# Moving dense pieces of a graph layer ahead of the edge counts, by three places in TensorE's order

## The chip, the cores and the metric

The kernel runs on one core of one Trainium2 chip. The metric is the device time of one launch in microseconds (us). The time of the kernel before is the median of three runs; one more execution was taken with the hardware profiler, and all rows below are from that one.

## What is computed

Four residual layers run on a graph of 1250 nodes with 512 features and 21250 directed edges. The change touches the first layer alone, and there its first half:

```python
# first layer (two graph convolutions, the first is shown)
z = layernorm(x)                                  # 1250 x 512
summed = segment_sum(z[src], dst)                 # adjacency counts times z
mean = summed / max(degree, 1)
h = relu(mean @ Wl0.T + bl0 + z @ Wr0.T)
# the kernel computes mean @ Wl0.T as (counts @ (z @ Wl0.T)) / degree
...
# then a second convolution, a product-key expert layer, a GIN layer, and attention
```

## The kernel before

The edges are sorted by destination and cut into 34 groups of 625 (`GROUPS`; five columns of 125, `PER`). VectorE turns each group into one-hot matrices (`onehots(n)`, L1111 to L1114), TensorE multiplies them into counts for a window of 46 destination nodes (`count(b)`, five matmuls on L1548 and five on L1551), and VectorE adds the window to the adjacency matrix in SBUF (`add_window(n)`, L1128). There are two buffers for the one-hots and two PSUM banks for the counts, so `onehots(n + 2)` stands behind `add_window(n)` on VectorE.

Beside this the dense half runs. The nodes are cut into 10 tiles of 125 rows (`TILES`). For each, ScalarE normalises the rows (`ln1(t)`, L806 to L816, with two one-column operations on GpSimd, L625 and L628), TensorE transposes them (`ln1_transposed`, L1557), ScalarE copies the transposes out (L822), and TensorE forms the two products: z @ Wl0.T from `wA` (L1583) and z @ Wr0.T from `wB` (L1594, then the bias on L1561). This work is cut into 40 pieces, four to a tile: piece 4t and 4t + 1 are the halves of the first product, 4t + 2 and 4t + 3 those of the second. The transposes of tile t + 1 are the last thing in piece 4t + 1; those of tile 0 stand in piece 0. ScalarE rounds the first product to fp16 (`neighbour_high`, L826), and VectorE takes the rest (`neighbour_low`, L1120). ScalarE's order is written out by hand: `ln1(0)`, `ln1_cols(0)`, `ln1(1)`, then for each t `neighbour_high(t)`, `ln1_cols(t + 1)`, `ln1(t + 2)`, `own_rows(t)` (L830), with its share of the fp16 casts of the adjacency matrix (`cast_counts`) before `own_rows(8)`.

TensorE's order in this stage is one list: count 0, count 1, then count n followed by piece n - 2, up to count 33 and piece 31, then pieces 32 to 39, with 20 matmuls of one column for the degrees (L1622) between pieces 35 and 36. Behind them come ten tiles of counts times features (L1709, L1714), which need the casts of the adjacency matrix and every `neighbour_low`.

The inputs are loaded by the SyncE queue in a fixed order: edges, three biases, rows of x for tiles 0 and 1 (`x_first`), `wA`; then, behind two waits for the biases, nine small bias copies, `wB`, the rows of x for tiles 2 to 9 (`x_in`, L488), and the weights of later stages. None of these waits for TensorE. `ln1(2)` waits for `x_in`.

Of the kernel before, what the change touches and what calls it, by code (L numbers as in the profile page):

```python
# [24 lines left out]
TILES = NODES // ROWS  # L25
# [4 lines left out]
GROUPS = EDGES // (EROWS * PER)  # L30
# [4 lines left out]
KEY_W = TILES * WIN  # L35
TILE_MULT, TILE_SHIFT = 8389, 20
ZERO_ACT, ZERO_DVE = 6, 3
DENSE_AT = 2
REM_WINDOW = 8
REM_GROUP = 2 + REM_WINDOW * WINDOWS  # L40
HEADS, DKEY, KEYS, TOPK = 8, 32, 256, 16
# [24 lines left out]
def build(nc, a, out):  # L66

    ctx = ExitStack()
    with ctx:
# [1003 lines left out]
        def _(v):  # L1073
# [34 lines left out]
            def onehots(n):  # L1108
                b = n % 2
                for j in range(PER):  # L1110
                    nc.vector.tensor_scalar(oh_key[:, b, j, :], iota_k, key_c[:, n, j:j + 1], None, ALU.is_equal)  # L1111
                nc.vector.tensor_tensor(oh_row[:, b, :, :], iota_b.unsqueeze(1).broadcast_to([EROWS, PER, 128]),
                                        node_c[:, n, :].unsqueeze(2).broadcast_to([EROWS, PER, 128]), ALU.is_equal)
                nc.vector.tensor_tensor(oh_dst[:, b, :, :], iota_w.unsqueeze(1).broadcast_to([EROWS, PER, WIN]),  # L1114
                                        rel_c[:, n, :].unsqueeze(2).broadcast_to([EROWS, PER, WIN]),
                                        ALU.is_equal).then_inc(adj_onehot, 1)

            def neighbour_low(t):
                v.wait_ge(z_high, t + 1)
                nc.vector.tensor_tensor(xA[0:ROWS, t, 1, :], psZ[t % 2], xA[0:ROWS, t, 0, :], ALU.subtract  # L1120
                                        ).then_inc(z_low, 1)

            def add_window(n):
                v.wait_ge(adj_counted, n + 1)
                v.wait_ge(adj_added, n + FREE)
                first = v.value_load(basei[0:1, n:n + 1], min_val=0, max_val=NODES - 1)
                w = adj[:, :, ds(first, WIN)]
                nc.vector.tensor_tensor(w, w, psAdj[n % 2], ALU.add).then_inc(adj_added, 1)  # L1128
# [11 lines left out]
            for n in range(GROUPS):  # L1140
                add_window(n)
                if n + 2 < GROUPS:
                    onehots(n + 2)
                piece = n - 1 - DENSE_AT
                if piece >= 0 and piece % 4 == 1:
                    neighbour_low(piece // 4)
            in_loop = (GROUPS - DENSE_AT - 2) // 4 + (1 if (GROUPS - DENSE_AT - 2) % 4 >= 1 else 0)
            for t in range(in_loop, TILES - 2):
                neighbour_low(t)


            v.wait_ge(adj_added, GROUPS + FREE)
# [1 line left out]
            with v.If(spread == 1):  # L1154
# [11 lines left out]
                with v.Fori(0, GROUPS) as gi:  # L1166
# [6 lines left out]
                    with v.Fori(0, WINDOWS) as wi:  # L1173

                        n = 3 + gi * REM_GROUP + 2 + REM_WINDOW * wi
# [355 lines left out]
        def _(pe):  # L1531
# [13 lines left out]
            def count(b):  # L1545

                for j in range(PER):
                    mm(psAdj[b][:, 0:TILES, :].rearrange("p s w -> p (s w)"), oh_row[:, b, j, :], oh_key[:, b, j, :],  # L1548
                       start=j == 0, stop=j == PER - 1)
                for j in range(PER):  # L1550
                    last = mm(psAdj[b][:, TILES, :], ones_b[0:EROWS, :], oh_dst[:, b, j, :],  # L1551
                              start=j == 0, stop=j == PER - 1)
                return last
# [6 lines left out]
            def bias(o, i, stop):  # L1560
                return mm(o, ones_b[0:65, 0:ROWS], biases[:, i, :], start=False, stop=stop)  # L1561

            def ln1_transposed(t):
                pe.wait_ge(ln1_act, 5 * t + 5)
                if t >= 1:
                    pe.wait_ge(z_cols, t)
                transpose4(psLn, norm_x[0:ROWS, :]).then_inc(z_tr, 1)

            def dense_piece(i):

                t, part = i // 4, i % 4
                x = x_cols[t % 2]
                fs = (0, 1) if part % 2 == 0 else (2, 3)
                if i == 0:
                    ln1_transposed(0)
                    pe.wait_ge(sage0_in, 16)
                if part < 2:
                    if part == 0:
                        pe.wait_ge(z_cols, t + 1)
                        if t >= 2:  # L1580
                            pe.wait_ge(z_low, t - 1)
                    for f in fs:
                        last = mm(psZ[t % 2], x[:, f, :], wA[:, f, :], start=f == 0, stop=f == FC - 1)  # L1583
                    if part == 1:
                        last.then_inc(z_dense, 1)
                        if t + 1 < TILES:
                            ln1_transposed(t + 1)
                else:
                    if i == 2:
                        pe.wait_ge(sage0_own_in, 16)  # L1590
                    if part == 2 and t >= 2:
                        pe.wait_ge(r_kept, t - 1)
                    for f in fs:
                        mm(psR[t % 2], x[:, f, :], wB[:, f, :], start=f == 0, stop=False)  # L1594
                    if part == 3:
                        pe.wait_ge(bias_set, 16 * 9)
                        bias(psR[t % 2], 0, True).then_inc(r_dense, 1)

            for n in range(GROUPS):
                pe.wait_ge(adj_onehot, n + 1)  # L1600
                count(n % 2).then_inc(adj_counted, 1)
                if n >= DENSE_AT:
                    dense_piece(n - DENSE_AT)
            in_loop = GROUPS - DENSE_AT
            dense_piece(in_loop)
            pe.wait_ge(adj_added, GROUPS + FREE)
            spread = pe.value_load(flagi[0:1, 0:1], min_val=0, max_val=1)
# [95 lines left out]
            for t in range(TILES):  # L1703
# [9 lines left out]
                k, i = terms[-1]  # L1713
# [321 lines left out]
```

## Time and profile before

| quantity | value |
|---|---|
| time, median of 3 runs | 1079.97 us (1079.84 to 1080.82) |
| time of the profiled execution | 1081.54 us |
| its span, first to last instruction | 1079.7 us |
| TensorE matmul busy | 1001.3 us, 93% of the span |
| VectorE busy | 682.6 us, 63% |
| ScalarE busy | 451.6 us, 42% |
| first stage (counts and dense pieces), end of its last matmul | 147.17 us |

The span is what lies between the first and last instruction; the time holds some 1.8 us more. Times in the rows are counted from the start of the span. In a row of the timeline the second number is the time from the first start to the last end of a merged group, and neighbouring matmuls overlap a little in it; the chain of waits counts each stretch once.

### The profile page before, as it was taken

The numbers are of one execution on the slowest core, as the hardware profiler recorded it, in microseconds if no ns is written. First come the engines' busy times: TensorE is split into PE (matmuls) and PEld (weight loads), VectorE is DVE, ScalarE is ACT, GpSimd is POOL, SyncE is SP. The second block draws the span as 40 slices with busy tenths as digits, with TensorE's granted clock in tenths as the row PEclk, the third lists the DMA queues.
The fourth block names the chain that finished last, engine by engine and source line by source line (L and its number), as shares of the span: only waits on it lengthen the run. The fifth ranks groups of instructions, "written<-read, shape, count | busy, mean of one in ns | idle before, by whom it ended". The sixth has DMA issues, their size and how long they took to land.

```text
span 1079.7 us, 21674 instructions
## 1 busy us (share of the span) xinstructions
PE 1001.3 (93%) x7404; PEld 707.2 (66%) x7404; DVE 682.6 (63%) x1951; ACT 451.6 (42%) x1033; POOL 201.5 (19%) x342
## 2 busy tenths in 40 slices
PE   2999999898999999898899789998999999999997
PEld 1444456666666666587778545546787777877775
DVE  7899835179999999990132354405576655766563
ACT  4433431023555555554221133315555455554552
POOL 2100000025666666654000100000000000000000
PEclk9999999999999999999999979999999999999999
DMA  5600020000000000220000044100000000000000
GB/s 139 158 1 1 1 60 2 11 11 11 11 9 9 9 9 9 78 75 2 1 2 2 0 123 90 33 16 1 2 10 9 9 9 0 9 9 9 9 0 20
DMA packets 23399, 26.29 MB, mean 24 GB/s; under 512 B 7746, under 2 KB 14146, under 8 KB 23340
## 3 DMA queue, kind: packets, MB, share of 16 engines
q1 hardware_dynamic: 23340, 25.48, 8.7%
q8 instruction: 40, 0.66, 0.3%
q14 instruction: 19, 0.16, 0.0%
HBM read 19.06 MB, written 2.56 MB: 20 GB/s over the span
## 4 chain that ended last, share of the span: by engine, by line
PE 60%; DVE 24%; issue 6%; ACT 4%; DMA 3%; POOL 1%; DVEq 1%; SPq 1%; ACTq 0%; POOLq 0%
PE ps L1689 10%; PE ps L1982 7%; PE ps L1899 6%; PE ps L1967 6%; DVE i L1312 5%; PE ps L1696 4%; PE ps L1709 4%; PE ps L1942 4%; DVE work L1342 4%; DVE v L1310 4%; PE ps L1594 3%; PE ps L1943 3%; DVE z L1340 3%; PE ps L1583 3%; DVE nmax L1481 3%
## 5 line engine op out<-in xcount | busy, mean ns | idle before, releaser
L1035 ACT ACTIVATE adj<-ps,nmax 125x226 f32<-125x226 f32 (+3 forms) x160 | 123.5, 777 | 143.1 <-DVE nmax L1481 74.0
L1481 DVE TENSOR_REDUCE nmax<-ps 125x1 f32<-125x1250 f32 x80 | 115.7, 1446 | 35.2 <-PE ps L1943 34.3
L1967 PEld LDWEIGHTS ps<-ident,adj 125*125 125x125 f32 x800 | 118.3, 187 | 17.4 <-DVE wC L1497 0.5
L1967 PE MATMUL ps<-ident,adj 125*125 125x125 f32 x800 | 128.1, 274 | 0.7 <-DVE wC L1497 0.3
L1689 PE MATMUL ps<-wD,colB 128*125 128x512 f32 x200 | 91.2, 599 | 6.1 <-ACT regB L1050 4.4
L759 POOL COPY adj<-rinv 125x512 f32<-125x512 f32 x10 | 6.1, 613 | 444.3 <-DVE rinv L1519 444.3
L1942 PE MATMUL ps<-adj,regA 128*125 128x512 f16 (+2 forms) x240 | 85.9, 358 | 3.0 <-ACT adj L1035 2.9
L1943 PE MATMUL ps<-adj,regA 128*125 128x512 f16 (+2 forms) x240 | 81.1, 338 | 0.0
L1689 PEld LDWEIGHTS ps<-wD,colB 128*125 128x125 f32 x200 | 36.1, 187 | 49.3 <-issue 43.2
L1312 DVE FIND_INDEX8 i<-v,work 125x8 uint32<-125x256 f32 x160 | 64.0, 419 | 0.0
L1310 DVE MAX8 v<-work 125x8 f32<-125x256 f32 x160 | 55.3, 412 | 10.6 <-ACT work L877 10.6
L1655 PE MATMUL ps<-adj,regA 125*128 125x125 f16 x800 | 49.4, 218 | 2.9 <-issue 2.9
L1982 PE MATMUL ps<-wA,work 125*64 125x125 f32 x400 | 51.5, 275 | 0.0
L1982 PE MATMUL ps<-wB,work 125*64 125x125 f32 x400 | 51.5, 275 | 0.0
L1982 PE MATMUL ps<-regB,work 125*64 125x125 f32 x400 | 51.3, 275 | 0.0
L1982 PE MATMUL ps<-wC,work 125*64 125x125 f32 x400 | 51.3, 275 | 0.0
L1637 PE MATMUL ps<-adj,regB 125*128 (+1 forms) x800 | 47.5, 222 | 2.2 <-DVE regB L1249 2.2
L1637 PEld LDWEIGHTS ps<-adj,regB 125*128 125x128 f16 x800 | 46.7, 99 | 3.6 <-DVE regB L1249 2.7
L1982 PEld LDWEIGHTS ps<-wA,work 125*64 125x64 f32 x400 | 42.0, 136 | 10.5 <-issue 6.8
L1548 PE MATMUL ps<-work 125*128 125x460 bf16 x170 | 41.6, 377 | 7.1 <-DVE work L1114 7.1
L1655 PEld LDWEIGHTS ps<-adj,regA 125*128 125x128 f16 x800 | 46.0, 97 | 3.1 <-issue 3.0
L1696 PE MATMUL ps<-colB,wA 128*128 128x125 f32 x320 | 40.0, 285 | 6.7 <-ACT colB L867 6.0
(250 smaller groups left out, 2119.9 us busy)
## 6 DMA issues: line engine op xcount, KB each, us to landing
xres<-in_x SPq DMA_DIRECT2D x10, 250.0 KB
out_x<-adj SPq DMA_DIRECT2D x10, 250.0 KB
regA<-in_x SPq DMA_DIRECT2D x1, 2000.0 KB
adj<-adj SPq DMA_DIRECT2D x8, 208.5 KB, 4.0
wA<-in_Wl0T SPq DMA_DIRECT2D x1, 1024.0 KB, 13.6
wB<-in_Wr0T SPq DMA_DIRECT2D x1, 1024.0 KB, 6.2
wC<-in_Wl1T SPq DMA_DIRECT2D x1, 1024.0 KB, 22.1
wD<-in_Wr1T SPq DMA_DIRECT2D x1, 1024.0 KB, 19.9
```

Source lines behind the costliest of these rows:

```text
L1035: nc.scalar.activation(probs[h % 2][:, lo:hi], psScore(h % 2)[:, lo:hi], ACT.Exp, bias=nmax[0:ROWS, h:h + 1], accum_out=psum_p[0:ROWS, i, ...
L1310: last = nc.vector.max(best, keys)
L1312: last = nc.vector.max_index(i16[0:ROWS, h, eight], best, keys)
L1481: nc.vector.tensor_reduce(nmax[0:ROWS, h:h + 1], psScore(h % 2), X, ALU.max, negate=True).then_inc(a_max, 1)
L1637: return mm(psAgg[:, f, :], x[0:ROWS, k, i, 128 * f:128 * f + 128], counts(k)[0:ROWS, at], start=start, stop=stop)
L1655: return mm(psSum[t][:, f, :], xA[0:ROWS, k, i, 128 * f:128 * f + 128], counts(k)[0:ROWS, t * ROWS:(t + 1) * ROWS], start=False, stop=stop)
L1689: last = mm(o, lhs[:, f, :], w[:, f, :], start=start and f == 0, stop=stop and f == FC - 1)
L1696: last = mm(o[:, c, :], w[:, f, 128 * c:128 * c + 128], rhs[:, f, :], start=f == 0, stop=f == FC - 1)
L1942: mm(o, q, key_h[:, h, lo:hi], start=True, stop=False)
L1943: last = mm(o, q, key_l[:, h, lo:hi], start=False, stop=True)
L1967: last = tr(psTP[bank][:, ROWS * (k - lo):ROWS * (k - lo + 1)], probs[h % 2][:, ROWS * k:ROWS * (k + 1)], idr)
L1982: last = mm(psPV[DHEAD * i:DHEAD * (i + 1), c, :], vals[:, k, DHEAD * h:DHEAD * (h + 1)], probT[h % 4][:, k, :], start=k == 0, stop=k == T ...
```

## The change

TensorE now runs piece 0 (with the transposes of tile 0) before count 0, and piece n + 1 behind count n. VectorE's `neighbour_low(t)` moves with its pieces: it stood in turn n = 4t + 4 and now stands in turn n = 4t + 1. The degree matmuls still stand behind the third piece after the first one that follows the loop, which are now pieces 38 and 35.

```diff
-DENSE_AT = 2
+AHEAD = 1
...
-                piece = n - 1 - DENSE_AT
-                if piece >= 0 and piece % 4 == 1:
+                piece = n - 1 + AHEAD
+                if piece % 4 == 1 and piece // 4 < TILES - 2:
                     neighbour_low(piece // 4)
-            in_loop = (GROUPS - DENSE_AT - 2) // 4 + (1 if (GROUPS - DENSE_AT - 2) % 4 >= 1 else 0)
-            for t in range(in_loop, TILES - 2):
-                neighbour_low(t)
...
+            for i in range(AHEAD):
+                dense_piece(i)
             for n in range(GROUPS):
                 pe.wait_ge(adj_onehot, n + 1)
                 count(n % 2).then_inc(adj_counted, 1)
-                if n >= DENSE_AT:
-                    dense_piece(n - DENSE_AT)
-            in_loop = GROUPS - DENSE_AT
+                dense_piece(n + AHEAD)
+            in_loop = GROUPS + AHEAD
             dense_piece(in_loop)
```

## Rows read from the trace of the kernel before

**Rows 1.** The page, busy time of each engine.
```profile
PE 1001.3 (93%) x7404; PEld 707.2 (66%) x7404; DVE 682.6 (63%) x1951; ACT 451.6 (42%) x1033; POOL 201.5 (19%) x342
```

**Rows 2.** Chain of waits, 0 to 215 us: start, length, what.
```profile
14.84 27.72 DMA regA<-in_x
...
44.55 1.96 POOL ln_s L625
...
48.20 0.65 PE ps L1557 x4
48.84 0.97 PE ps L1548 x5
49.82 0.12 PE ps L1551 x5
49.94 1.80 PE ps L1594 x4
...
60.67 0.43 PE ps L1557 x4
...
128.41 3.44 PE ps L1583 x8
...
135.93 2.27 PE ps L1622 x20
138.19 5.32 PE ps L1583 x8
...
147.17 4.10 PE ps L1709 x19
...
192.57 6.20 PE ps L1637 x80
...
207.29 4.44 PE ps L1637 x80
```

**Rows 3.** Timeline, 0 to 50 us: start, length, engine, line, operation, [idle before].
```profile
3.25 0.44 SPq L481 DMA_DIRECT2D wA<-in_Wl0T  x1
...
16.28 0.72 ACT L816 ACTIVATE norm_x<-norm_x,ln_s 125x512 f32<-125x512 f32 x1 [0.47 <-POOL ln_s L628]
...
19.43 2.10 PE L1548 MATMUL ps<-work 125*128 125x460 bf16 x5 [5.12 <-DVE work L1114]
...
28.14 1.08 PE L1557 MATMUL ps<-ident,norm_x 125*128 125x125 f32 x4
...
42.59 0.63 ACT L806 ACTIVATE norm_x<-regA 125x512 f32<-125x512 f32 x1 [6.66 <-DMA regA<-in_x]
```

**Rows 4.** DMA issues: size, us from issue to landing.
```profile
wA<-in_Wl0T SPq DMA_DIRECT2D x1, 1024.0 KB, 13.6
```

**Rows 5.** Window of one tile: length, busy by engine, granted clock, DMA share.
```profile
100.04:112.30 12.26, 12.26 (x62) 6.02 (x61) 12.24 (x34) 4.73 (x11) 0.97 (x2) 1.00 0.00 0
```

**Rows 6.** Line L625: count, shortest/median/longest ns, first and last start.
```profile
L625 POOL TENSOR_SCALAR ln_s<-ln_s x10: 190/306/1948, 15.2 to 124.9; 125x1 f32<-125x1 f32 x10
```

**Rows 7.** Timeline, 46 to 150 us, ScalarE and VectorE.
```profile
46.06 0.39 DVE L1114 TENSOR_TENSOR work<-xs 125x230 bf16<-125x230 f32 x1
...
122.94 0.64 ACT L806 ACTIVATE norm_x<-regA 125x512 f32<-125x512 f32 x1
...
125.83 0.72 ACT L816 ACTIVATE norm_x<-norm_x,ln_s 125x512 f32<-125x512 f32 x1 [0.32 <-POOL ln_s L628]
...
140.03 0.69 DVE L1120 TENSOR_TENSOR regA<-ps,regA 125x512 f16<-125x512 f32 x1 [2.15 <-ACT adj L840]
```

**Rows 8.** Windows in which the clock was granted at half.
```profile
139.00:140.00 1.00, 1.00 (x3) 0.48 (x2) 0.00 (x0) 1.00 (x2) 0.00 (x0) 0.50 0.00 0
...
194.00:195.00 1.00, 1.00 (x13) 1.00 (x11) 0.00 (x0) 0.00 (x0) 0.00 (x0) 0.50 0.00 0
```

**Rows 9.** Timeline of TensorE behind an idle stretch, and the same line later.
```profile
627.47 12.90 PE L1899 MATMUL ps<-regB,wA 128*128 128x417 f32 x28 [4.69 <-DVE wA L1450]
...
642.01 18.46 PE L1899 MATMUL ps<-regB,wA 128*128 128x417 f32 x52 [0.24 <-DVE adj L1464]
```

## Prediction

> **What bounds the kernel now.** The busy times say TensorE: 93% of the span [rows 1]. They don't say what its idle time is worth, so the chain of waits was read next, for the first 215 us. It has three parts. Up to 48.2 us it is not TensorE at all: it is the load of the rows of x for tiles 2 to 9, issued at 14.84 and landed at 42.56, then ScalarE's and GpSimd's layer norm of tile 2, and at 48.20 the transposes of tile 2 on TensorE [rows 2]. The timeline agrees: ScalarE had stood 6.66 us waiting for that load when it began at 42.59 [rows 3]. From 48.20 to 147.17 the chain is TensorE without a gap: counts (0.98 + 0.12 = 1.10 us), pieces (1.80), and once a tile transposes (0.43) [rows 2] and a bias (0.22, what is left of the tile's 12.26 [rows 5]). From 147.17 it is the tiles of L1709, so whatever moves 147.17 moves the end. The window of one tile shows that VectorE is nearly full beside it, 12.24 of 12.26 us busy, where TensorE needs 4 x 2.90 + 0.65 = 12.25 [rows 2, 5].
>
> The question is thus how much of TensorE's work of the stage is done when tile 2 comes, and how much remains.
>
> **What the change moves.** No instruction is added or removed. Ahead of 48.20, TensorE has now done counts 0 to 7 and pieces 0 to 5, the transposes of tile 2 being the end of piece 5, behind count 7. After the change piece 5 stands behind count 4. The transposes of tile 2 still need the same ScalarE result, and that needs the same load; the load is issued by SyncE behind waits for the biases alone, so nothing that TensorE does can bring it forward. With a single in-order list TensorE can't reach counts 5, 6 and 7 while it waits. They ran under the load before and now run after it: 3 x 1.10 = **+3.3 us**. Pieces that lie side by side cost 3.44 / 2 = 1.72 instead of 1.80 [rows 2]; three fewer do, +0.24. Sum **+3.5**.
>
> The same by walking to the end. Count 33 starts 28 counts, 28 pieces, 7 biases and 7 transposes behind 48.84, at 48.84 + 28 x 2.90 + 7 x 0.65 = 134.6; before it was 25, 25, 6 and 6, at 125.2, so 9.4 later. Behind it three pieces fewer are left, which takes back 3 x 1.80 + 0.43 (the transposes of tile 9 fall ahead of count 33 now) = 5.8. Net +3.5 again.
>
> **The early part.** The layer norm of tile 0 ends at 17.00 [rows 3], and wA lands at 3.25 + 13.6 = 16.9 [rows 3, 4]. Four slow transposes (1.08), a copy of 0.6 and a piece at the half pace of L1583 behind 138.19 (some 3.6) put the end of piece 0 at 22.4, where count 0 now starts instead of at 19.43 [rows 2, 3]. So VectorE, whose add and third one-hots wait behind count 0, begins some 3 us later. It costs nothing: even with the next count and piece slow, piece 5 comes at 22.4 + 15.2 (5 counts, 5 pieces, 0.65) + 3.2 = 41 us, ahead of the layer norm of tile 2. VectorE, at 2.9 us a group, has one-hots 5 and 6 ready and stands idle from about 41. The 5 us hole ahead of count 0 is used, and what it earns is lost in a hole of 5 to 7 us that opens between the products and the transposes of piece 5.
>
> **Two further terms.** First the clock. The count behind 48.84 has full pace now [rows 2], since the hole ahead of 48.20 is short. One of 5 us would not be harmless. Behind 2.24 us of idleness the 80 matmuls of L1637 took 6.20 instead of 4.44, with the clock at 0.50, which is 1.2 GHz, for most of it: 1.8 us lost [rows 2, 8]. Behind 4.69 us of idleness the 28 matmuls at 627.47 took 12.90, where at the later pace of that line they would take 28 x 18.46 / 52 = 9.9: 2.9 or 3.0 lost [rows 9]. I take the middle, **+2.3**; nearest in length is the larger, and the wide half of a count slows by more than two (2.10 against 0.98 [rows 2, 3]). Without any loss 0, at most 2.9.
>
> Second the layer norm of tile 2. L625, one column on GpSimd, took 1.95 us there, against a median of 0.31 [rows 2, 6]. It ended 0.05 us behind the last one-hot operation of VectorE's batch (46.06 + 0.39 = 46.45) [rows 7]. Tile 9's layer norm ran with VectorE near idle: from the start of L806 to that of L816 2.89 us [rows 7], against 4.83 for tile 2 (42.59 to 47.42). If VectorE held it up, it no longer does, since VectorE is idle by then: **-1.9**. If the load traffic of that moment did, nothing changes: 0. I take the first, with 3 chances in 5. The Trainium skill, "GPSIMD Engine Reference", section "Key points", says that GpSimd shares its SBUF interfaces with VectorE and contends with instructions that read two SBUF inputs or run in a two-port mode. By that rule the term is -1.9, and without it 0; the trace bears it out in one L625 of ten, and nine beside the same kinds of VectorE work took about 0.2 to 0.4.
>
> **What is late next, at the far end.** The tiles of L1709 need TensorE free, the casts and neighbour_low(9). Before, ScalarE's last cast ended at 139.9, 13.5 behind the last count (125.2 + 1.10 = 126.4) [rows 7]. Some 0.7 of that was ScalarE being busy with the transposes of tile 9, gone now; then come own_rows(8), neighbour_high(9) and neighbour_low(9), so 12.8 + 1.9 = 14.7 behind count 33. TensorE's own rest is 3.7 + 5.2 + 2.3 + 1.9 = 13.1, plus 1.9 if the clock falls again behind the degree matmuls as it did at 138.19 (5.32 instead of 3.44, clock 0.50 [rows 2, 8]): 15.0. They tie within 0.3, counted as nothing; if the clock does not fall, the casts hold the stage and only 0.3 is gained. The next loads (wq into wA, the keys into wB) move with piece 37 and 39 but are used over 60 us later.
>
> **Sum.** +3.5 + 2.3 - 1.9 = +3.9. The profiled execution (1081.54) would be at 1085.4; the median stood 1.57 below it, so 1079.97 + 3.9 = **1083.9**.
>
> **Rivals.**
> - *L625 stays long* (load traffic holds it, not VectorE): +5.8, 1085.8. For it: nine L625 beside VectorE's work were short.
> - *The clock costs nothing*: +1.6 with a short L625, 1081.6. For it: the hole may be short; against: both long holes of this trace were followed by half clock.
> - *TensorE stays slow all the way*: it then reaches piece 5 late. All early work at half pace ends at 22.4 + 30.4 = 52.8, 4.6 behind 48.2, and the clock rises soon after: 3.5 + 4.6 = +8.1 to 9, about 1088.5. For it: the early counts and the transposes of tile 0 were slow, until 29.2 us [rows 3]. Against: those had holes between them, this stretch has none.
> - *Faster: the load is not what holds tile 2.* If the rows landed by 37 us, piece 5 would find tile 2 ready at 41, there would be neither hole nor slow clock, and the stage would end 48.2 - 41 = 7.2 earlier for the 3.5 later: 1076.3. It decides where tile 2 is ready 3.5 us before 48.2 without a slow clock, so at a landing below 41 with the short layer norm and below 39 with a slow clock to pay. Against: the load's issue at 14.84 depends on nothing that changes, and 27.7 us of landing would have to become 24 or less.
> - *It does nothing in the end*, 1080: the two half-clock stretches of the stage (behind the hole, and behind the degree matmuls) fall so that the second is missed where it was met before (-1.9, down to the casts' 14.7 only), the first costs little and L625 is short. That needs three things at once.
>
> **Chances.** Forecast 0.42, L625 long 0.30, no clock loss 0.12, slow throughout 0.06, load early 0.05, nothing 0.05. The range for 8 in 10 goes from 1081.2 (below the second rival) to 1086.8 (long L625 with the larger clock loss, 3.5 + 2.9 = +6.4, and a little). A difference of 0.2%, or 2.2 us, is about what a measurement of this kernel can tell from none. Slower by more holds the forecast, the long L625 and the slow rival: 0.78. Within holds the no-loss case (+1.6) and the last: 0.17. Faster: 0.05.
>
> **What would show it.** After the change: count 0 starts at about 22; the load lands at 42.5 as before; TensorE stands idle 5 to 7 us behind piece 5's products, ended by L816; the first matmuls behind it run at clock 0.50; L625 of tile 2 takes 0.3 or 1.95; the last count ends at about 136 to 138; L1709 starts at about 151. Wrong would be: a landing time that moved, or a hole that is not there.

## The result, and the profile after

| | before | after |
|---|---|---|
| time, median of 10 runs each | 1079.84 us (1077.00 to 1080.82) | 1083.29 us (1081.49 to 1085.88) |
| the profiled execution | 1081.54 us | 1082.79 us |
| its span | 1079.7 us | 1080.9 us |
| the tiles of counts times features start at | 147.17 us | 150.16 us |

The changed kernel is slower: the ratio of the times is 1.0037 (95% interval 1.0026 to 1.0048), which is 4.0 us (2.8 to 5.2); between the medians lie 3.45 us. The forecast was 1083.9, +3.9. In the changed file the lines have moved up by two or three: the tiles are L1707 (L1709 before), a count is L1545 and L1548, the transposes are L1554, the products L1580 and L1591, the degree matmuls L1620.

The page after, busy times, shows nothing of it; every number is within 0.8 us of [rows 1]:

```profile
span 1080.9 us, 21674 instructions
PE 1001.7 (93%) x7404; PEld 708.0 (65%) x7404; DVE 682.5 (63%) x1951; ACT 451.9 (42%) x1033; POOL 201.5 (19%) x342
```

The chain of waits after, 0 to 215 us (start, length, what), answers to [rows 2]:

```profile
14.75 27.45 DMA regA<-in_x
...
44.18 0.20 POOL ln_s L625
...
45.87 1.10 PE ps L1554 x4
46.97 1.92 PE ps L1545 x5
48.89 0.19 PE ps L1548 x5
49.08 2.59 PE ps L1591 x4
51.67 0.98 PE ps L1545 x5
52.65 0.12 PE ps L1548 x5
52.77 1.80 PE ps L1591 x4
...
195.78 4.57 PE ps L1635 x80
```

The load lands at 14.75 + 27.45 = 42.20, 0.36 ahead of its landing before. L625 is short now, 0.20 instead of 1.96. The transposes of tile 2 start at 45.87 instead of 48.20, and transposes, count and piece behind them are slow: 1.10 + 1.92 + 0.19 + 2.59 = 5.80 us, where at the pace of the next ones they take 0.43 + 0.98 + 0.12 + 1.80 = 3.33. That is 2.47 us lost. The windows of the same stretch (length, busy by engine, granted clock, DMA share, GB/s) show the lower level of the clock, 1.2 GHz, from the hole to 50 us:

```profile
44.00:46.00 2.00, 0.13 (x1) 0.13 (x2) 0.00 (x0) 1.64 (x4) 0.74 (x2) 0.50 0.41 127
...
49.00:50.00 1.00, 1.00 (x4) 0.48 (x3) 0.17 (x1) 0.97 (x3) 0.47 (x2) 0.50 0.14 20
...
51.00:52.00 1.00, 1.00 (x5) 0.39 (x4) 1.00 (x5) 0.09 (x1) 0.00 (x0) 1.00 0.00 0
```

The timeline after (start, length, engine, line, operation, idle before), first the early part and the hole, then the far end:

```profile
18.22 3.75 PE L1580 MATMUL ps<-wA,colA 128*125 128x512 f32 x4 [0.76 <-ACT colA L822]
...
21.76 1.86 PE L1545 MATMUL ps<-work 125*128 125x460 bf16 x5
...
35.85 1.96 PE L1580 MATMUL ps<-wA,colB 128*125 128x512 f32 x4
...
42.22 0.63 ACT L806 ACTIVATE norm_x<-regA 125x512 f32<-125x512 f32 x1 [15.57 <-DMA regA<-in_x]
...
45.87 1.10 PE L1554 MATMUL ps<-ident,norm_x 125*128 125x125 f32 x4 [8.06 <-ACT norm_x L816]
...
49.83 0.68 DVE L1128 TENSOR_TENSOR adj<-adj,ps 128x506 f32 x1 [9.75 <-PE ps L1548]
...
135.39 0.28 PE L1548 MATMUL ps<-work,ones_b 125*128 125x46 bf16 x5
...
149.41 0.69 DVE L1120 TENSOR_TENSOR regA<-ps,regA 125x512 f16<-125x512 f32 x1 [0.16 <-ACT regA L826]
...
150.16 4.32 PE L1707 MATMUL ps<-regA,adj 125*125 125x512 f16 x19 [1.20 <-DVE regA L1120]
```

TensorE has finished the products of piece 5 at 37.81 and stands idle for 8.06 us, with counts 5, 6 and 7 behind the wait and VectorE stopped with it (9.75 us). The last count ends at 135.67. The stage then waits 1.20 us for `neighbour_low(9)`, which VectorE could start only when ScalarE's last cast was done.

The ledger of the stage: tile 2 comes 2.33 earlier; 3 counts are left over, 3.3, and pieces without a count between add 0.24; the clock costs 2.47, less the 0.22 that the slow transposes had cost before; the far end gives back 0.5. The sum is -2.33 + 3.54 + 2.25 - 0.5 = +2.96, and the starts differ by 150.16 - 147.17 = 2.99.

This pair of executions differs by only 1.25 us in all. The profiled one of before met a second slow stretch in the 80 matmuls at 192.57, 6.20 us [rows 2]; the one of after did not, 4.57 (the row at 195.78). That is 1.63 of the 2.99 given back; the code there is the same in both, so it is put down to chance, and the medians are the better measure.

### The profile page after: what moved, and what is told of

It reads as the page before. It is cut to its first block, busy times and chain, and to the rows that moved or that the text cites. A ratio compares the mean times of both kernels' runs of the same rounds, so it can differ in the third digit from the quotient of the medians.

```text
span 1080.9 us, 21674 instructions
## 1 busy us (share of the span) xinstructions
PE 1001.7 (93%) x7404; PEld 708.0 (65%) x7404; DVE 682.5 (63%) x1951; ACT 451.9 (42%) x1033; POOL 201.5 (19%) x342
## 4 chain that ended last, share of the span: by engine, by line
PE 59%; DVE 24%; issue 6%; ACT 5%; DMA 3%; DVEq 1%; POOL 1%; SPq 1%; ACTq 0%; POOLq 0%
PE ps L1687 10%; PE ps L1980 7%; PE ps L1897 6%; PE ps L1965 6%; DVE i L1309 5%; PE ps L1694 4%; PE ps L1707 4%; PE ps L1940 4%; DVE work L1339 4%; DVE v L1307 4%; PE ps L1941 3%; DVE z L1337 3%; DVE nmax L1478 3%; PE ps L1545 3%; DMA regA<-in_x 3%
## 5 line engine op out<-in xcount | busy, mean ns | idle before, releaser
L1980 PEld LDWEIGHTS ps<-wA,work 125*64 125x64 f32 x400 | 42.0, 136 | 10.5 <-issue 6.8
L1764 PEld LDWEIGHTS ps<-diag,work 125*128 125x128 f32 x320 | 39.3, 204 | 10.5 <-issue 6.7
```

The costliest lines, as they stand in the source:

```text
L1980: last = mm(psPV[DHEAD * i:DHEAD * (i + 1), c, :], vals[:, k, DHEAD * h:DHEAD * (h + 1)], probT[h % 4][:, k, :], start=k == 0, stop=k == T ...
```

## The experiments

The run of before beside them had medians of 1078.66, 1078.93 and 1079.69 us (23 executions each), so each kernel is given as a ratio to its own. Line numbers move by a few from kernel to kernel; the operations are the same.

**The load as the cause, and the best version.** The rows of x for tiles 2 and 3 get their own load and semaphore, issued right behind `wA`; `ln1(2)` waits for that one, `ln1(4)` for the rest. Once on the changed kernel, once on the kernel before.

```diff
             sp.dma_start(wA[:, :, :], w_view(a["Wl0T"])).then_inc(sage0_in, 16)
+            sp.dma_start(regA[0:ROWS, 2:4, :], x_tiles[:, 2:4, :]).then_inc(x_next, 16)
...
-            sp.dma_start(regA[0:ROWS, 2:TILES, :], x_tiles[:, 2:TILES, :]).then_inc(x_in, 16)
+            sp.dma_start(regA[0:ROWS, 4:TILES, :], x_tiles[:, 4:TILES, :]).then_inc(x_in, 16)
...
                 elif t == 2:
+                    act.wait_ge(x_next, 16)
+                elif t == 4:
                     act.wait_ge(x_in, 16)
```

> The changed kernel, with the rows of x for tiles 2 and 3 as a load of their own, issued right behind wA and ahead of the bias copies; tiles 4 to 9 follow where the one load stood. Theory A (the load holds tile 2, and the counts behind piece 5 lie idle under it): no hole behind piece 5's products at 37.8, count 5 starts near 38.4 instead of 46.9, the last count ends near 125, and the tiles of L1707 start near 140 instead of 150.2, held by the casts: about 7 us faster than before, 1072 to 1074. Rival B (the order itself is the worse one, for the late count 0 or the far end, and the load is only beside it): no faster than the same load split in the kernel before, so 1078 or more.

Measured: 1072.76 us (1071.43 to 1073.12), ratio 0.9941 (0.9922 to 0.9960). The chain of waits of that kernel, the second product of tile 1 and straight behind it the transposes of tile 2 (L1558):

```profile
36.87 1.80 PE ps L1584 x4
38.67 0.43 PE ps L1558 x4
```

and its timeline of TensorE where the tiles begin:

```profile
140.49 1.73 PE L1711 MATMUL ps<-regA,adj 125*125 125x512 f16 x7 [1.20 <-DVE regA L1124]
```

There is no hole and no slow clock: 8.06 + 2.47 = 10.5 us should go, less some 0.9 by which the early part ran later in this execution (piece 5's products end at 38.67 instead of 37.81). The tiles start at 140.49, 9.7 earlier than in the changed kernel, and the time is in the range of theory A, where rival B had 1078 or more. The next kernel has the same load with the old order, and is not faster. So it is not the new order by itself that costs: the wait for the load is shown to be what made the change slower.

> The kernel before with the same split load. Theory A: the hole of 1.12 us ahead of the transposes of tile 2 goes, nothing else: about 1.1 us faster, 1078.7. Rival B: the same gain as in the changed kernel, so that the two differ by 3 us as without the split.

Measured: 1079.55 us (1075.14 to 1082.24), ratio 1.0003 (0.9985 to 1.0020). The chain of waits of that kernel:

```profile
47.20 0.43 PE ps L1561 x4
...
136.97 3.63 PE ps L1587 x8
...
144.25 4.10 PE ps L1713 x19
```

The transposes of tile 2 start at 47.20, 1.0 earlier than before, and no longer wait. The tiles start 2.9 earlier, but 1.7 of that is the product behind the degree matmuls, 3.63 here and 5.32 in the profiled execution of before [rows 2]. The early load alone gives nothing that the times can show; the 1.1 us expected lies inside the interval. So order and load earn only together: with both, 6 us below before; with either alone, nothing or a loss.

**The same wait approached in steps.** Pieces one place later than before:

```diff
-DENSE_AT = 2
+DENSE_AT = 3
```

> The kernel before with the pieces one place later (piece n - 3 behind count n). Theory A: count 8 then lies ahead of the transposes of tile 2 too, in the 1.1 us in which TensorE waited for them: the stage ends 1.1 us earlier, 1078.7. Rival B (pieces early or late matter by the far end): one piece more behind the last count, so 1 to 2 us slower.

Measured: 1079.67 us, ratio 1.0018 (1.0003 to 1.0033); both ends are above 1, so the expected gain is a miss. The timeline of TensorE shows what was left out of that estimate:

```profile
29.09 2.10 PE L1548 MATMUL ps<-work 125*128 125x460 bf16 x5 [0.59 <-DVE work L1114]
...
31.21 1.08 PE L1557 MATMUL ps<-ident,norm_x 125*128 125x125 f32 x4
...
50.00 0.59 PE L1557 MATMUL ps<-ident,norm_x 125*128 125x125 f32 x4
```

A fourth early count runs at the slow pace (2.10) behind one more wait for VectorE, so the transposes of tile 0 come 3.1 us later than at 28.14 [rows 3]. Those of tile 2 then start at 50.00, with no idle time before them: the load has landed by then, and the late start binds in its place. The kernel before had only about 1 us between the two. Rival B, one piece more behind the last count, expected the same sign. But TensorE has no idle time from 50.00 to the start of the tiles at 147.57, so where the piece stands in that stretch costs nothing. In this execution the tiles start only 0.40 later than before; the rest of the ratio's 1.9 us is not explained.

One place further ahead than the change:

```diff
-AHEAD = 1
+AHEAD = 2
```

> The changed kernel with two pieces ahead of count 0 and piece n + 2 behind count n. Theory A: count 4 is displaced too, 1.1 us; and since behind the last count the casts and neighbour_low now last longer than TensorE's own rest (14.7 against 11 to 13), the piece that is no longer behind it takes nothing back: 2.9 us later than the changed kernel's start of L1707, 153.1, about 1086. Without that far-end bound it is +1.1, 1084.4. Rival B (the far end alone, no load): no hole is longer, and the time is that of the changed kernel plus 1.8.

Measured: 1088.13 us (1087.83 to 1089.35), ratio 1.0091 (1.0072 to 1.0110). That is 2 us more than expected by the medians and 3 to 4 by the ratio. The timeline of TensorE:

```profile
137.64 0.28 PE L1548 MATMUL ps<-work,ones_b 125*128 125x46 bf16 x5
...
152.59 7.11 PE L1707 MATMUL ps<-regA,adj 125*125 125x512 f16 x19 [3.30 <-DVE regA L1120]
```

The last count ends at 137.92, 2.25 later than in the changed kernel: one count and one piece more stand behind the wait (2.9), and the slow stretch behind the hole cost 0.8 less here. So a fourth count is displaced, and rival B, which has none, falls. The tiles start 14.67 behind that count, where the far end said (152.59 against 153.1). What was not foreseen is the price of that wait: 3.30 us idle behind the 20 degree matmuls, and the first 19 matmuls of the tile take 7.11 instead of 4.32. The windows of that kernel have the granted clock at 0.50 until 158:

```profile
156.00:158.00 2.00, 2.00 (x6) 1.12 (x5) 0.00 (x0) 0.00 (x0) 0.00 (x0) 0.50 0.17 66
```

Pieces level with the counts, piece n behind count n:

```diff
-DENSE_AT = 2
+DENSE_AT = 0
```

This edit is on the kernel before, with its loops.

> The kernel before with piece n behind count n. Theory A: counts 6 and 7 are displaced, +2.2; the hole is 1 to 3 us and its clock price between 0 and 1.8; the layer norm of tile 2 may be short: between the two kernels, 1080 to 1083. Rival B (not the load but the pieces ahead of count 0): no loss at all, 1079.8, since nothing stands ahead of count 0.

Measured: 1080.17 us, ratio 1.0009 (0.9997 to 1.0021). It lies between the two kernels, but the times alone don't tell it from no loss, which rival B expected. The trace does: nothing stands ahead of count 0, and the hole ahead of tile 2 is there. The timeline of TensorE, and a window beside it:

```profile
47.10 1.10 PE L1557 MATMUL ps<-ident,norm_x 125*128 125x125 f32 x4 [3.80 <-ACT norm_x L816]
```

```profile
47.00:48.00 1.00, 0.90 (x5) 0.84 (x6) 0.00 (x0) 1.00 (x3) 0.00 (x0) 0.50 0.34 117
```

The hole is 3.80 us, longer than the 1 to 3 expected and under half of the changed kernel's, and the clock has fallen in it all the same. From the start of the transposes to the start of the second count behind them it is 6.13 us (47.10 to 53.23), against 3.38 in the kernel before: 2.75 lost, where at most 1.8 was expected. Taken the same way, the changed kernel lost 2.26 behind its 8.06 us, and the kernel with two pieces ahead 1.45 behind 7.84. A shorter hole is thus no cheaper by its clock. The tiles start at 149.33, 2.16 later than before.

**Only the early part.** Piece 0 and the transposes of tile 0 ahead of count 0, on the kernel before; count 2 stands alone in exchange, so that no later piece moves.

```diff
+            dense_piece(0)
             for n in range(GROUPS):
...
-                if n >= DENSE_AT:
+                if n >= DENSE_AT + 1:
                     dense_piece(n - DENSE_AT)
```

> The kernel before with one part of the change alone: transposes of tile 0 and piece 0 ahead of count 0, count 2 without a piece, and from count 3 on piece n - 2 behind count n as before. Theory A: the first hole is used, but counts 0 to 7 still lie ahead of the transposes of tile 2, so nothing is displaced and nothing is gained while the load lands at 42.5: the hole ahead of tile 2 grows from 1.1 to 2 or 3 us, with at most one half-clock stretch (0 to 1.8 us) behind it. Time 1079 to 1080.5. Rival B (the late count 0 is what costs): slower by its 2.3 us, 1081 or more.

Measured: 1079.16 us, ratio 0.9999 (0.9984 to 1.0015): no difference, as expected. The timeline of TensorE shows why the early hole earns nothing:

```profile
22.48 2.09 PE L1548 MATMUL ps<-work 125*128 125x460 bf16 x5
...
28.96 2.10 PE L1548 MATMUL ps<-work 125*128 125x460 bf16 x5 [3.16 <-DVE work L1114]
...
148.80 4.26 PE L1710 MATMUL ps<-regA,adj 125*125 125x512 f16 x19
```

The hole of 5.12 us ahead of count 0 [rows 3] is filled, and one of 3.16 opens ahead of the third count, since VectorE's third group of one-hots stands behind the adding of count 0. TensorE reached the transposes of tile 2 only at 50.20, at full pace and straight behind a piece, so it did not wait for the load; the expectation had it waiting there. In this execution the tiles start 1.63 later than at 147.17. The interval of the times reaches up to 1.6 us, so the late count 0 may cost something in this kernel; in the changed kernel the wait for the load hides it. The chain of waits:

```profile
48.40 1.80 PE ps L1583 x4
50.20 0.43 PE ps L1557 x4
```

**The clock behind the hole.** The changed kernel with 34 matmuls of 512 columns into a PSUM bank that is free at that time, between the products and the transposes of piece 5 (extra work, no change of the result).

```diff
                         last.then_inc(z_dense, 1)
+                        if t == 1:
+                            for _ in range(34):
+                                mm(psE, ones_b[0:65, :], biases[:, 0, :], start=True, stop=True)
```

> The changed kernel with 34 matmuls of 512 columns (bf16, results unused) between the products and the transposes of piece 5, some 7.4 us in a hole of 8.1. If the hole's price is partly the clock: transposes of tile 2 take 0.43 instead of 1.10, the count behind them 1.10 instead of 2.1, the last count ends 2.4 us earlier, L1707 starts near 147.8 and the time is 2.4 us below the changed kernel, near 1081. If the clock costs nothing: the same time as the changed kernel, 1083.3.

Measured: 1081.34 us, ratio 1.0022 (1.0012 to 1.0031), against 1.0037 for the change: 0.0015 x 1079 = 1.6 us less. The timeline of TensorE:

```profile
38.53 7.50 PE L1585 MATMUL ps<-biases,ones_b 65*128 65x512 bf16 x34
46.63 0.65 PE L1554 MATMUL ps<-ident,norm_x 125*128 125x125 f32 x4 [0.60 <-ACT norm_x L816]
...
48.22 1.96 PE L1594 MATMUL ps<-wB,colB 128*125 128x512 f32 x4
```

Transposes, count and piece are back at full pace, 3.55 us from 46.63 to 50.18 instead of 5.80. That is 2.25 us, the clock's share, and the trace shows it. Tile 2 itself came 0.76 later here (46.63 against 45.87; the load landed at 42.95), so the second count behind it starts 1.50 earlier (50.01 against 51.51), and the tiles start 1.50 earlier than in the changed kernel (148.66), not the 2.4 expected. The 1.6 us of the times agree with that, but their uncertainty is about as large, and they would not show it alone.

**What holds L625.** The changed kernel again, where VectorE is idle when tile 2's layer norm runs. Operations are put on VectorE beside it, writing to memory that is free at that time: four with two SBUF inputs, or twelve with one.

```diff
+                if n == 4:
+                    v.wait_ge(ln1_act, 12)
+                    for i in range(4):
+                        nc.vector.tensor_tensor(..., iota_b..., node_c..., ALU.is_equal)
```

> The changed kernel with four operations like L1112 (two SBUF inputs, results unused, 0.74 us each) on VectorE during the layer norm of tile 2, from about 43.2 to 46.2. If VectorE's work is what held L625 in the kernel before: L625 starts near 44.2 and ends with the last of them, near 46.2, 1.8 us later than in the changed kernel. If the load traffic was it: 0.19 us as there.

Measured in one execution: 1082.46 us. The timeline:

```profile
43.29 3.03 DVE L1147 TENSOR_TENSOR regB<-work,xs 125x640 bf16<-125x640 f32 x4 [2.93 <-ACT ln_s L808]
...
44.26 0.64 POOL L625 TENSOR_SCALAR ln_s<-ln_s 125x1 f32<-125x1 f32 x1 [21.65 <-ACT norm_x L810]
44.98 1.01 POOL L628 TENSOR_TENSOR ln_s<-ln_s,nhalf 125x1 f32<-125x1 f32 x1
```

```diff
+                    for i in range(12):
+                        nc.vector.tensor_scalar(..., iota_k, key_c[:, 0, 0:1], None, ALU.is_equal)
```

> The same with twelve operations like L1111 (one SBUF input, fp16, 0.25 us each). Tells which kind holds GpSimd: if both kinds do, L625 ends with the last of them near 46.2; if only two-input ones do, it takes 0.2 to 0.4.

Measured in one execution: 1083.22 us. The timeline:

```profile
43.47 2.84 DVE L1149 TENSOR_SCALAR regB<-work,xs 125x460 bf16<-125x460 f16 x11 [2.72 <-ACT ln_s L808]
...
44.44 0.19 POOL L625 TENSOR_SCALAR ln_s<-ln_s 125x1 f32<-125x1 f32 x1 [22.00 <-ACT norm_x L810]
44.71 0.63 POOL L628 TENSOR_TENSOR ln_s<-ln_s,nhalf 125x1 f32<-125x1 f32 x1
```

With two inputs, L625 takes 0.64 and L628 1.01, against 0.19 and 0.55 in the changed kernel, where VectorE was idle; with one input L625 takes 0.19. The four two-input operations take 3.03 / 4 = 0.76 each, so they end at about 44.05, 44.81, 45.56 and 46.32. L625 ends at 44.90 and L628 at 45.99: L625 just behind the end of the operation that ran when it began, and L628 at no such end (the boundaries inside the group are only computed). So two-input work on VectorE holds a GpSimd operation up, but by 0.9 us in all, where the first expectation had 1.8 and the two operations of tile 2 took 1.96 more in the kernel before than in the changed one. These four operations are not the whole of what a batch of one-hots does.

The batches themselves show more. One batch is five operations of L1111, one of L1112 and one of L1114. In the changed kernel L625 of tile 1 fell into one (timeline):

```profile
19.37 1.32 DVE L1111 TENSOR_SCALAR work<-work,xs 125x460 bf16<-125x460 f16 x5
19.94 1.85 POOL L625 TENSOR_SCALAR ln_s<-ln_s 125x1 f32<-125x1 f32 x1 [4.44 <-ACT norm_x L810]
...
21.35 0.38 DVE L1114 TENSOR_TENSOR work<-xs 125x230 bf16<-125x230 f32 x1
```

It began 0.57 us behind the start of the batch and ended at 21.79, 0.06 behind the end of L1114. Tile 2 in the kernel before is the same case: begun at 44.55, 0.47 behind the start of its batch (44.08), and ended 0.05 behind L1114 [rows 2, 7]. In the twelve traces fifteen L625 began 0.47 us or more behind the start of a batch, and all fifteen ended 0.04 to 0.06 behind its L1114, however long that made them (0.40 to 1.95 us). Those that began at most 0.32 behind the start took 0.2 to 0.4, with one exception: in the kernel with the 34 fillers one begun 0.01 behind it was held to the end as well, 2.45 us.

**Both together, balanced.** The kernel before with the early load, piece 0 ahead of count 0, count 0 without a piece, and then piece n behind count n:

```diff
-DENSE_AT = 2
+DENSE_AT = 0
...
+            dense_piece(0)
             for n in range(GROUPS):
...
-                if n >= DENSE_AT:
+                if n >= DENSE_AT + 1:
                     dense_piece(n - DENSE_AT)
```

> The early load of tiles 2 and 3, piece 0 ahead of count 0, count 0 alone, then piece n behind count n. One piece more is left behind the last count than in the changed kernel, and TensorE waited 1.2 us there for the casts (rows of the first run, at 140.49). Theory: the last count comes 1.8 us earlier, TensorE's own rest and the casts' chain are then about as long, and L1709 starts 1.2 us earlier, near 139.3: 1071.5. If the far end is not the bound: the same as the first run, 1072.8.

Measured: 1073.35 us (1071.87 to 1077.04), ratio 0.9947 (0.9930 to 0.9964), so not better than the changed kernel with the early load: the expected gain is a miss. The chain of waits:

```profile
134.35 2.27 PE ps L1627 x20
136.62 5.33 PE ps L1598 x8
...
142.17 4.10 PE ps L1714 x19
```

Behind the 20 degree matmuls the eight of the next product took 5.33 instead of 3.44, as in the kernel before [rows 2]. Without that the tiles would have started at 140.3, still 1.0 later than expected. TensorE waited twice for one-hots in the early part (0.92 us at 28.72, 0.15 at 37.97), so the last count came only 1.0 earlier, not 1.8, and behind it TensorE's own rest is now the longer one: it has no idle time there. The five shortest executions, 1071.87 to 1072.41, are near the shortest of the first kernel (1071.43).

## Why the prediction was right, point by point

- **The early part: right.** Piece 0 ends and count 0 starts at 21.76, forecast 22.4; VectorE's later start costs nothing here, since TensorE waits for tile 2 in any case.
- **Three counts displaced, +3.5: right.** Behind the slow stretch the two kernels keep the same pace, and the ledger above closes with this term as it stood. The split load adds the proof from the other side: without the wait the same order gains.
- **The load does not move: right,** 42.20 against 42.56. The rival of an early load falls.
- **TensorE reaches the wait at about 41, with a hole of 5 to 7: too late.** The step "even with the next count and piece slow" was not needed. Count 0's wide half took 1.86 instead of 2.10 and the next piece 1.96 (the timeline's merged length, full pace), so the products of piece 5 were done at 37.81 and the hole was 8.06. The time does not depend on it, since the hole's end is set by the load.
- **The clock, +2.3: right, and in part by luck.** 2.47 in the trace, 2.25 against before; taken out by the 34 fillers. For a hole of 5 to 7 us the prediction took the middle of what had followed 2.24 and 4.69 us of idleness, and the hole was 8.06. The price does not go by the hole's length: it was 2.75 behind 3.80 us and 1.45 behind 7.84. The rival without any loss had +1.6; the fillers left +2.4 by the ratio, with the load 0.75 later than in the changed kernel.
- **L625 short again, -1.9: right in size,** 1.76 measured, and tile 2 was ready 2.33 earlier in all (0.36 of it the landing, 0.21 other). That the load traffic did it is ruled out: from 44 to 46 us the DMA share is 0.41 beside the short L625 and was 0.50 beside the long one, and with the split load one L625 of 0.30 us ran at 41.63, in a window (40 to 42 us) of 0.92. VectorE's batch did it, as the fifteen ends at L1114 show. Which property of the batch holds it, the two-input work or another, is shown only in part. The prediction counted nine short L625 against VectorE as the cause; six of them began within 0.14 us of the start of a batch, too early to be held, one (0.40, at 31.69) was in fact held to the end of its batch, and two ran beside other work. The Trainium skill, "GPSIMD Engine Reference", section "Key points", has GpSimd share its SBUF interfaces with VectorE and contend with instructions that read two SBUF inputs or run in a two-port mode. By that rule the trace agrees for two inputs (0.64 and 1.01 beside them, 0.19 beside none); whether the one-input operations ran in a two-port mode no row says.
- **The far end counted as nothing: 0.5 off.** The clock did not fall behind the degree matmuls in this execution, so the casts and `neighbour_low(9)` held the stage: 150.16 - 135.67 = 14.5 behind the last count, where 14.7 was worked out for that case and 15.0 for the other. TensorE idles 1.20 there.
- **The sum.** +3.9 forecast against +2.99 at the start of the tiles and +3.45 between the medians; the difference is the 0.4 of an earlier tile 2 and the 0.5 of the far end. Both go one way, so the sum is 0.9 too large against the trace. That the times came nearer, 0.1 by the ratio and 0.45 by the medians, is luck within an interval of 2.8 to 5.2.

What stays open: why a held L625 outlasts several of VectorE's operations and ends with the batch. The traces show when it is held, but four two-input operations alone held it for 0.64 us only, and twelve one-input operations not at all.

## What to carry to other kernels

On an engine with one in-order list, all work that can run before a load lands should stand ahead of the wait for it. Moving the waiting piece forward puts other work behind the wait, and that work then costs its full time. Before reordering, look for the step in the chain that no order can bring forward, here one load of 2 MB of which the first quarter was wanted; splitting it made the same reordering a gain of 6 us instead of a loss of 3.5. And where two limits lie about 1 us apart, as load and early start did here, lifting one alone earns little: the early load alone gave a ratio of 1.0003, the early piece alone 0.9999.

## What the runs showed of the hardware

- **The load that binds kept the DMA engines busy to a third.** From 20 to 25 us, with the rows of x under way, the windows of the changed kernel read a DMA share of 0.33 and 125 GB/s:

```profile
20.00:25.00 5.00, 5.00 (x17) 2.00 (x16) 1.86 (x7) 1.26 (x2) 2.35 (x2) 1.00 0.33 125
```

  The Trainium skill, "DMA: Bandwidth & Descriptors", section "Why a DMA increments its semaphore by 16 and not by 1", says that a transfer is spread over the largest number of engines up to 16 that divides the slowest dimension on both of its sides. For 125 partitions that is 5 of 16, or 0.31; by that rule the trace agrees. A load shaped otherwise was not tried.
- **The clock can fall behind the degree matmuls without an idle gap.** They take 2.27 us back to back, and the eight matmuls behind them took 5.33 us in some executions and 3.6 in others. Where 3.30 us of idleness came behind them instead, the first 19 matmuls of the tiles took 7.11 instead of 4.32, 2.8 us more.
- **Such stretches are the likely source of the scatter.** Each costs some 1.6 to 1.9 us in these rows, and one can be there in one trace and not in the next where the code is the same, as at 192.57 before and 195.78 after. The 69 executions of before beside the experiments spread over 1075.06 to 1082.70 us, and they go with the clock: the median is 1077.5 in the 28 whose mean granted clock was 0.986 or more, and 1080.2 in the 12 with 0.981 or less. A difference of 1 us, as in the early load alone, can't be told from that in a dozen executions.
- **A small GpSimd operation can be held by VectorE for the rest of a batch.** L625 took 0.19 us beside an idle VectorE. Begun 0.47 us or more into a batch of one-hots, it ended 0.04 to 0.06 us behind the batch's last operation, fifteen times in fifteen.
- **At the start the granted-clock column does not go with the pace.** It reads 1.00 for 16 to 20 us, while the products of piece 0 took 3.75 us for what later took 1.96. With only the early part changed, a piece took the same 3.75 us at 33.96, where the column reads 0.50. So the clock was probably the lower one at the start too, though the row says otherwise:

```profile
16.00:20.00 4.00, 2.87 (x6) 1.53 (x7) 3.85 (x16) 2.72 (x8) 0.06 (x1) 1.00 0.80 281
```
